# Last layer's output product: fp32 operands in two slots in place of a three-way split

## What was changed

The raw output weight is loaded into a buffer of its own at the start, and neither rounded nor split. ScalarE copies the transposed attention result once, as fp32, into one of two slots, and the output product is one fp32 matmul per chunk. VectorE's part of the split falls away, and so do the waits for it.

```diff
-        w_hi = sb("f_w_hi", [P, 4, EC, E], F32R)
-        w_lo = sb("f_w_lo", [P, 4, EC, E], F32R)
+        w_hi = sb("f_w_hi", [P, 3, EC, E], F32R)
+        w_lo = sb("f_w_lo", [P, 3, EC, E], F32R)
+        wo = sb("f_wo", [P, EC, E])
...
-        at_hi = sb("f_at_hi", [P, EC, P], F32R)
-        at_lo = sb("f_at_lo", [P, EC, P], F32R)
+        at = sb("f_at", [P, 2, EC, P])
...
-                for n, w_parts in ((QK, (wq, wk)), (GATE, (wg,)), (VALUE, (wv,)), (OUT, (w_out,))):
+                for n, w_parts in ((QK, (wq, wk)), (GATE, (wg,)), (VALUE, (wv,))):
                     if n == VALUE:
                         sp.wait_ge(w_done, QK + 1)
-                    if n == OUT:
-                        sp.wait_ge(way_done, 1)
...
+                sp.dma_start(wo[:], chunked(w_out)).then_inc(loaded[OUT], 16)
...
-                def split_attn(n):
+                def take_attn(n):
                     act.wait_ge(at_ps, n + 1)
-                    if n > 0:
-                        act.wait_ge(o_ps, n)
-                    nc.scalar.copy(at_hi[:], by_chunk(bA[:])).then_inc(at_hi_done, 1)
+                    if n >= 2:
+                        act.wait_ge(o_ps, n - 1)
+                    nc.scalar.copy(at[:, n % 2], by_chunk(bA[:])).then_inc(at_done, 1)
...
-                    if k == 0:
-                        round_weight(OUT)
...
                     if n == 0:
-                        pe.wait_ge(w_done, OUT + 1)
+                        pe.wait_ge(loaded[OUT], 16)
                     else:
                         pe.wait_ge(x_done, n)
                     for e in range(EC):
-                        last = matmul3(nc, bO[:], at_hi[:, e], at_lo[:, e], w_hi[:, OUT, e], w_lo[:, OUT, e],
-                                       start=e == 0, stop=e == EC - 1)
+                        last = nc.tensor.matmul(bO[:], at[:, n % 2, e], wo[:, e], start=e == 0, stop=e == EC - 1)
...
-                def split_attn(n):
-                    dve.wait_ge(at_hi_done, n + 1)
-                    nc.vector.tensor_tensor(at_lo[:], by_chunk(bA[:]), at_hi[:].bitcast(F32), ALU.subtract).then_inc(at_done, 1)
...
                         split_weight(VALUE)
-                        split_weight(OUT)
-                        dve.wait_ge(w_done, 4)
+                        dve.wait_ge(w_done, 3)
...
-                    if k >= LATE:
-                        split_attn(k - LATE)
```

More of the change, by code:

```diff
@@ L2513, in phase_f @@
         var_done, std_done, gated = sem("f_var_done"), sem("f_std_done"), sem("f_gated")
-        attn_done, at_ps, at_hi_done, at_done = sem("f_attn_done"), sem("f_at_ps"), sem("f_at_hi_done"), sem("f_at_done")
+        attn_done, at_ps, at_done = sem("f_attn_done"), sem("f_at_ps"), sem("f_at_done")
         o_ps, x_done, out_stored = sem("f_o_ps"), sem("f_x_done"), sem("f_out_stored")
@@ L2703, in _ @@
                     if k >= LATE:
-                        split_attn(k - LATE)
+                        take_attn(k - LATE)
                     if k + 1 < NT:
                         take_qk(k + 1)
-                    if k == 0:
-                        round_weight(OUT)
                     if k < NT:
```

## What the kernel has to compute

```python
x = silu(x_prev * conv_w[:, 0] + x * conv_w[:, 1])   # along the batch axis, length 4
q, k, v, g = silu(x @ Wq), x @ Wk, x @ Wv, x @ Wg    # rotary on q and k
...
qk = einsum('bhld,bhmd->bhlm', q_exp, k_exp) * HDK ** (-0.5) * tril   # l, m in 0..3
o = einsum('bhlm,bhmd->bhld', qk, v)
o = (o - mean(o)) / sqrt(var(o) + EPS)
out = (silu(g) * o) @ Wout
x = x + out
```

## The kernel as it stood

| | |
|---|---|
| median of 3 runs | 2039.81 us (2038.74 to 2041.6) |
| profiled execution | 2039.64 us, span 2037.7 us |
| busy TensorE, VectorE, GpSimd, ScalarE | 85%, 62%, 52%, 37% of the span |
| mean granted TensorE clock | 0.919 of full speed |
| phase f | from about 1733 us to the end |
| 1872.9 to 1935.5 us (four tiles) | TensorE busy 56.0 us, VectorE 49.9, GpSimd 33.6, ScalarE 25.3 |
| 1991 to 2037.7 us (the last four tiles) | TensorE busy 21.2 us, VectorE 25.5; granted clock 0.73 |

### Profiler output for the unedited kernel

The page is one execution under the profiler, slowest core; times in us unless marked ns, Lnnn a source line. Parts: engine busy times, 40 slices in busy tenths (PEclk is TensorE's granted clock), DMA queues, the critical chain, the costliest instruction groups (busy, mean ns, idle before and its releaser), DMA issues. The chain is left out here.

```text
span 2037.7 us, 34076 instructions
## 1 busy us (share of the span) xinstructions
PE 1726.7 (85%) x10987; PEld 1382.1 (68%) x10988; DVE 1262.9 (62%) x2352; ACT 760.1 (37%) x1942; POOL 1060.2 (52%) x1009
## 2 busy tenths in 40 slices
PE   5999994867994999999999578874999998588994
PEld 4777783656983999999999444433667666477773
DVE  6555665876221555666666469973676776478775
ACT  3234436732111323233333234432555555434431
POOL 4455573413777999888930276612233330656440
PEclk9999996888996999999999789996899999699997
DMA  7961002012555777677744454412000000300000
GB/s 286 395 247 37 22 17 78 21 52 78 210 209 156 239 234 250 228 234 237 234 139 135 169 155 124 124 31 84 2 2 2 2 2 2 105 6 16 21 16 26
DMA packets 105794, 235.63 MB, mean 116 GB/s; under 512 B 12849, under 2 KB 17585, under 8 KB 105521
## 3 DMA queue, kind: packets, MB, share of 16 engines
q1 hardware_dynamic: 72400, 132.50, 18.8%
q0 software_dynamic: 28160, 92.30, 14.4%
q10 hardware_dynamic: 5088, 8.84, 1.2%
HBM read 133.46 MB, written 100.14 MB: 115 GB/s over the span
## 5 line engine op out<-in xcount | busy, mean ns | idle before, releaser
L1607 PE MATMUL bank<-r_up_hi,r_xt_hi 128*128 x508 | 182.9, 360 | 10.1 <-POOL r_down_lo L1543 10.1
L1609 PE MATMUL bank<-r_up_lo,r_xt_hi 128*128 x508 | 171.8, 338 | 0.0
L1608 PE MATMUL bank<-r_up_hi,r_xt_lo 128*128 x508 | 171.4, 337 | 0.0
L2246 ACT ACTIVATE e_prob<-bank,e_neg_top 128x128 f32<-128x128 f32 (+3 forms) x256 | 131.7, 525 | 100.6 <-DVE e_neg_top L2398 90.8
L2398 DVE TENSOR_REDUCE e_neg_top<-bank 128x2 f32<-128x256 f32 (+3 forms) x128 | 104.1, 823 | 66.7 <-PE bank L2309 64.4
L1674 DVE TENSOR_TENSOR r_ht_lo<-bank,r_ht 128x128 fp32r<-128x128 f32 x127 | 37.0, 291 | 164.7 <-ACT r_ht L1566 164.7
L1118 POOL DMA_INDIRECT x_slots<-c_xn,c_slot_i x96 | 93.8, 978 | 82.6 <-DVE c_slot_i L1364 53.7
L1784 POOL DMA_INDIRECT d_picked<-y_slots,c_slot_i x96 | 106.4, 1109 | 27.9 <-issue 27.9
L2319 PE MATMUL bank<-ident,e_prob 128*128 128x128 f32 x640 | 106.8, 288 | 12.1 <-DVEq L2420 4.5
L1566 ACT CAST r_ht<-bank 128x256 fp32r<-128x256 f32 x127 | 47.4, 373 | 181.4 <-PE bank L1617 181.4
L1540 POOL TENSOR_TENSOR r_up_lo<-r_up_raw,r_up_hi 128x1536 fp32r<-128x1536 f32 x32 | 111.8, 3493 | 0.0
(11 more groups left out here) (389 smaller groups left out, 5248.6 us busy)
## 6 DMA issues: line engine op xcount, KB each, us to landing
r_rows<-x_slots SPq DMA_DIRECT2D x127, 256.0 KB, 3.3
y_slots<-r_y SPq DMA_DIRECT2D x127, 256.0 KB, 2.6
x_slots<-c_zeros SPq DMA_DIRECT2D x15, 2048.0 KB, 19.1
r_up_raw<-in_wg_all_dram POOLq DMA_DIRECT2D x32, 384.0 KB, 4.1
r_up_raw<-in_wu_all_dram POOLq DMA_DIRECT2D x32, 384.0 KB, 4.6
r_down_raw<-in_wd_all_dram POOLq DMA_DIRECT2D x32, 256.0 KB, 4.9
r_down_raw<-in_wd_all_dram POOLq DMA_DIRECT2D x64, 128.0 KB, 5.9
rounded_context<-a_w_raw ACTq DMA_DIRECT2D x16, 256.0 KB, 2.0
```

Source lines behind the costliest of these rows:

```text
L1607: nc.tensor.matmul(out, xt_hi[:, u.slot(2), c], hi, start=c == 0, stop=False)
L1608: nc.tensor.matmul(out, xt_lo[:, u.slot(2), c], hi, start=False, stop=False)
L1609: last = nc.tensor.matmul(out, xt_hi[:, u.slot(2), c], up_lo[:, k, c, :].rearrange("p a n -> p (a n)"), start=False, stop=c == EC - 1)
L2246: nc.scalar.activation(prob[:, u % 2, j, 0:cols], bank[j][:, 0:cols], ACT.Exp, bias=neg_top[:, PLACE[t] % 4, h:h + 1], accum_out=total[:, ...
```

## Expected

The last phase was taken as limited by TensorE and VectorE alternately; -30.7 us waits, -4 clock restarts, +10 fp32, +10 moved waits made about -15 us. Forecast 2025 us, range 2016 to 2036.

## Measured

The edit saved 0.79% of the run time.

The changed kernel takes 2023.82 us (median of 4 runs, 2022.94 to 2024.81) against 2039.73 us before: ratio 0.9921, 95% interval 0.9904 to 0.9938, so 12.6 to 19.6 us faster. The profiled execution took 2023.65 us, with a span of 2021.4 us.

A forecast was written before the change was run, and what follows sets the result against it.

The forecast's parts named there:

- The wait of 30.7 us at the output product: Last phase: TensorE's 11 waits before the output product, for VectorE's low half of the attention tile, should go: -30.7 us.
- the sum: Whole kernel: -30.7 us waits, -4 lower-clock restarts, +10 fp32, +10 moved to the transposes, so about -15 us.
- About 10 us of it should move to the transposes: Attention transposes, last phase: part of the removed wait should reappear where VectorE needs about as long as TensorE, +10 us.
- fp32 should cost 0.6 us in each of 16 tiles: Output product: fp32 matmuls should take longer than the twelve before, about 0.6 us per tile, +10 us.
- The 3.06 us that stood for the twelve: Output product before the change: twelve matmuls at full clock, 2030.77 to the addition at 2033.87, against 3.70 us in fp32.
- 4 us should come back from matmuls that no longer restart at the lower clock: TensorE, last phase: without the waits, matmuls should no longer restart at the lower clock, -4 us.
- The weight's rounding and split: Output weight's preparation: lies beside a busy TensorE, so dropping it should free little.
- the load of the output weight right behind the value weight: Start of the last phase: a smaller risk that this load delays it by 1 to 2 us.
- VectorE's own saving: VectorE, last phase: the low-half operation falls away, 16 times 0.70 us; no term in the total.
- Some 4 us of the gain should lie in the last four tiles: End of the last phase: some 4 us of the predicted 15 us gain should fall in the last four tiles.

## Afterwards

### Why the prediction came out near the time, and where its sum was off

The main cause of the gain is the wait that fell away: the output product no longer waits for a VectorE subtraction that stood behind the dot products and the weighting of another tile. With the fp32 product kept and that wait put back, the kernel took 2045.8 us, slower than before the change (ratio 1.0038, 1.0021 to 1.0055); with the same VectorE work but without the wait it took 2030.9 us, and the last phase alone was 18.3 us shorter. With no fp32 at all and the subtraction only moved forward in VectorE's order, the kernel took 2026.5 us; the kernel before took 2039.5 us in the same series.

- The wait of 30.7 us at the output product should vanish. It did; 2.7 us remained there, for ScalarE's copy in the last four tiles, which the sum left out.
- About 10 us of it should move to the transposes of the attention result, since VectorE is nearly as loaded as TensorE in two tiles of every four. Their wait rose from 10.8 to 21.7 us, by 10.9. With the copy's 2.7 us the waits gave 17.1 us, where the sum had 20.7: this is the term that made the gain smaller than the sum.
- fp32 should cost 0.6 us in each of 16 tiles, 10 us in all. At full clock the price on TensorE is as said: 3.43 us for eight records against 2.80 us for twelve matmuls 0.233 us apart, 16 times 0.63 is 10.1. (The 3.06 us that stood for the twelve runs to the end of the last of them; to the addition it is 3.10.) On the path it was less: 7.8 us of the last phase where the product still waited for VectorE, and 4.6 us where it did not (with float32r kept and the low half left out the phase took 287.3 us, with fp32 291.9). Without the wait two things made it less. TensorE's granted clock was 0.95 with fp32 and 0.92 with float32r (what raised it no run shows), so that from the first normalization of a tile to the end it was busy 5.8 us longer with fp32, not 10.1; and the transposes waited 21.7 us with it against 23.1 without. At the lower clock the price of fp32 is higher: its records start 0.853 us apart and float32r matmuls 0.427, which makes 6.8 us for eight and 5.1 us for twelve. The Trainium skill, in the page "FP8 and Floating Point Precision", section "TensorE Precision Notes", counts 4 passes through the array for true fp32; the trace comes near that at full clock, with 0.857 us for an fp32 chunk, 3.7 times the 0.233 us of one float32r matmul.
- 4 us should come back from matmuls that no longer restart at the lower clock. With float32r kept and the low half left out, TensorE was busy 183.0 us where it had been busy 184.6, from the first normalization of a tile to the end, so with the same kind of matmuls and no wait the clock gave back 1.6 us. Together with the fp32 form it was more: fp32 adds 10.1 us at full clock and the busy time rose by only 4.2, to 188.8 us, at a granted clock of 0.95 in place of 0.91. So fp32 and clock together cost 4.2 us, where the sum had 6.
- The weight's rounding and split should free little, and the load of the output weight right behind the value weight could delay the start by 1 to 2 us. Neither shows: from the phase's first load to the first normalization it took 76.0 us before and 75.9 after.
- VectorE's own saving, 16 times 0.70 us, was named without a price. Put back without the wait it cost 2.5 us of the phase; by the medians that kernel took 7.1 us longer than the changed one, and where all of that lies is open.
- Some 4 us of the gain should lie in the last four tiles, so about 11 in the other twelve. It was 5.7 us in the last four (45.3 to 39.6) and 7.3 in the other twelve (64.0 to 61.4, 62.8 to 61.4, 56.8 to 53.5). Twelve tiles gave less, since half of each group of four still follows VectorE: that half went from 35.55 to 31.96 us, while TensorE's half grew from 27.23 to 29.46.

So in its own phase the change gave 13.0 us, and 12.1 in a repeat on another chip, where the sum said 15: the waits gave 3.6 us less than the sum had, and fp32 with the clock cost 1.8 us less. That the total of 15.9 us came so close to 15 was luck: 3.3 us of it arose ahead of the phase (3.4 in the repeat), which no step of the prediction contained. About 2 us of them lie in the routed experts' phase: from its first to its last gate-and-up product it is 500.2 and 500.0 us in the two profiles before, 497.7 and 498.2 in the two after, with the same instructions. The granted clock was 0.99 in the two before and 1.00 in the two after. It does not simply follow the changed program: with the subtraction only moved forward, the weight split as before, the same stretch took 498.4 us at 1.00, and with the low half left out 500.3 us at 0.99. Why the clock differed is open.

### What to carry to other kernels

When an engine waits for a short operation of another one, look at what stands ahead of that operation in its queue, before trying to make it cheaper: here 0.69 us of work cost a wait of up to 7.1 us, and moving it forward shortened the phase by 14.2 us, where leaving it out, with the same kind of matmuls, gave 17.6. A wait that is taken away comes back in part at the next place where the same two engines meet, so price it per group of tiles and by the engine that is the limit there. And the price of a dearer matmul form at full clock is not what the kernel pays: of 10.1 us here 4.6 stayed, since the granted clock was higher with it and a little of it fell into time that had been waiting.

### What the runs showed of the hardware

VectorE's time for one and the same operation depends on what GpSimd does beside it. The four weightings of the last position (two inputs from SBUF, 128 x 512), first in the kernel before, then in the changed one, then in a kernel that leaves the low half out (VectorE timeline: start us, us):

```profile
1896.99 3.57 DVE L2873 TENSOR_TENSOR f_scratch<-f_v,f_dot 128x512 f32<-128x512 f32 x4
```

```profile
1887.41 4.67 DVE L2869 TENSOR_TENSOR f_scratch<-f_v,f_dot 128x512 f32<-128x512 f32 x4
```

```profile
1889.81 2.50 DVE L2873 TENSOR_TENSOR f_scratch<-f_v,f_dot 128x512 f32<-128x512 f32 x4
```

GpSimd in the changed kernel, the same time:

```profile
1887.71 2.12 POOL L2581 TENSOR_TENSOR f_rot<-f_qk,f_sin 128x256 f32<-128x256 f32 x2 [3.20 <-ACT f_qk L2643]
1889.91 1.62 POOL L2584 TENSOR_TENSOR f_qk<-f_qk,f_cos 128x512 f32<-128x512 f32 x1
1891.61 1.59 POOL L2585 TENSOR_TENSOR f_qk<-f_qk,f_rot 128x512 f32<-128x512 f32 x1
```

Where the low half was left out, GpSimd began these operations at 1891.65 us, and only the last 0.7 us of the weighting ran beside them. What counts is which engine began first. In the changed kernel eight of the 36 weightings that write this buffer began while an operation of GpSimd was already under way, and took 1218 to 1771 ns. The other 28 took 684 to 693 ns, also those beside which GpSimd began one later or at the same moment. The addition of the product, with one input from PSUM, shows no such spread in all 16 tiles of the changed kernel, though four of them began while GpSimd multiplied two inputs from SBUF (minimum, median, maximum in ns):

```profile
L2901 DVE TENSOR_TENSOR x_sb<-x_sb,bank x16: 675/684/689, 1819.3 to 2017.6; 128x512 f32<-128x512 f32 x16
L2869 DVE TENSOR_TENSOR f_scratch<-f_v,f_dot x36: 684/691/1771, 1797.1 to 1997.9; 128x512 f32<-128x512 f32 x36
```

The Trainium skill, "SBUF — State Buffer", section "Who interferes with whom", says that a VectorE instruction with two SBUF inputs contends with a GpSimd instruction that reads SBUF, and one with at most one SBUF input, outside certain fast modes, does not. These rows agree: 684 to 1771 ns for the one with two SBUF inputs, 675 to 689 ns for the other. So a change of schedule that touches neither operation still changed what they cost: the four weightings took 4.67 us in one kernel and 2.50 us in another.
